# Both halves of the first transposed input in one DMA queue: a fused attention and expert layer on one core

## The chip, the cores and the metric

The kernel runs on one core of one Trainium2 chip. The metric is the device time of an execution in microseconds (us); lower is better. All work in this layer is float32, or pairs of rounded parts that stand for it.

## The reference

The input is x of 2 x 512 x 256. First comes causal self-attention with 16 heads of 16, then a residual and a LayerNorm, then a mixture of 8 experts of which each token uses 2, then another residual and LayerNorm.

```python
q, k, v = x @ Wq.T, x @ Wk.T, x @ Wv.T              # 16 heads of 16
attn = softmax(causal(q @ k.T / 4)); out = (attn @ v) @ Wp.T
x = layernorm(x + out)
coeff = the two best of softmax(x @ router_w.T), scaled to sum to 1
h = silu(x @ gate_w.T) * (x @ up_w.T)               # 8 experts of 96
x = layernorm(x + sum over experts of coeff * (h @ down_w.T))
```

## The kernel before

The two batch rows (b = 0, 1) of 512 tokens go through the layer in turn, overlapped by one list of steps, PLAN_TEXT, that every engine walks in the same order and of which each engine does its own. A step is written NAME.g.u. There is no scheduler at run time: an engine does its steps in list order and waits on semaphores in between, so a wait on TensorE holds up all that follows on TensorE.

The opening is what the change touches. Before any step, TensorE runs 7 bf16 matmuls on a cleared tile (L692). Then it walks the list, which begins, as far as TensorE is concerned, with PJ.0.0, PJ.0.2, PJ.0.3, PJ.0.1, PJ.0.4, PJ.1.4, PJ.1.0 and so on. A step PJ.g.u is one half (k = u mod 2) of one of four projections (n = u div 2) for batch row g; two halves accumulate in one PSUM bank. It multiplies a 128 x 128 block of the projection weights wqk (tile early) by 512 columns of the transposed input xT (tile early too) at L709, in float32. The trace has two weight loads and two matmul records for each such step. At L697 to L702 the step waits for its data:

- wqk[:, 0], 256 KB, for n = 0 and 1 (PJ.g.0 to PJ.g.3); wqk[:, 1], 256 KB, for n = 2 and 3;
- for g = 0: xT half k = 0 or k = 1 of the first batch row, 256 KB each, by the step's own k; this is "the first transposed input" of the title;
- for g = 1: xT of the second batch row, 512 KB in one transfer.

After the projections of a head group ScalarE rounds the result to qk (PH, L427), VectorE makes the rest (PL, L552), and GpSimd sends three DMAs (FI.g.u, L299) that lay the parts out in the tile stack. The first scores (S1.0.0, L740) wait for these three. The value projection (VP, L722) needs wv, 256 KB; its first step in list order is VP.1.0.

The loads are issued from two queues. SyncE's (L305 to L312): xT half 0, wv, xT of the second batch row, the router weights, x of the first row, wp, x of the second row, the down-projection weights. ScalarE's (L420 to L422): wqk[:, 0], xT half 1, wqk[:, 1]. In the profile's DMA table the first queue is q1, the second q10; GpSimd's is q0. After its loads SyncE sends only small rows of maxima (NE, ND, L319) and the output.

Of the kernel before, what the change touches and what calls it, by code (L numbers as in the profile page):

```python
# [14 lines left out]
B, S, D = 2, 512, 256  # L15
H, HD = 16, 16
KC = D // P
# [147 lines left out]
def layer_kernel(nc, xT_d, x_d, wqk_d, wv_d, wp_d, wr_d, wgu_d, wd_d, out_d):  # L165
    with ExitStack() as ctx:
# [3 lines left out]
        def sem(name):  # L170
            return ctx.enter_context(nc.semaphore(name))

        early = sb("early", [P, 14 * 256])
        xT = early[:, 0:KC * B * S].rearrange("p (k n) -> p k n", k=KC)
# [69 lines left out]
        ld_xT = [sem(n) for n in ("ld_xT0_k0", "ld_xT0_k1", "ld_xT1")]  # L244
# [20 lines left out]
        def after(eng, name, a, b):  # L265

            eng.wait_ge(done[name], COUNT[name, a, b])
# [34 lines left out]

        @block.sync
        def _(sp):
            sp.dma_start(xT[:, 0, 0:S], xT_d[:, 0, 0:S]).then_inc(ld_xT[0], 16)  # L305
            sp.dma_start(wv[:, :, :], wv_d).then_inc(ld_wv, 16)
            sp.dma_start(xT[:, :, S:2 * S], xT_d[:, :, S:2 * S]).then_inc(ld_xT[KC], 16)
            sp.dma_start(wr_raw[:, :, :], wr_d).then_inc(ld_wr, 16)
            sp.dma_start(x[:, 0:NT, :], x_d[:, 0:NT, :]).then_inc(ld_x[0], 16)
            sp.dma_start(wp[:, :, :], wp_d).then_inc(ld_wp, 16)  # L310
            sp.dma_start(x[:, NT:2 * NT, :], x_d[:, NT:2 * NT, :]).then_inc(ld_x[1], 16)
            sp.dma_start(wd_raw[:, :, :], wd_d).then_inc(ld_wd, 16)  # L312
            for step, g, u in PLAN:
                if step in ("NE", "ND"):
                    n = 0 if step == "NE" else 1
                    after(sp, ("NH", "NL")[n], g, 0)
                    row = PARTS * n + PARTS - 1
                    for p in range(2):
                        sp.dma_start(stack[g // 2][row:P:HALF, 2 * (g % 2) + p, 1, :].bitcast(F32),  # L319
                                     nm[n][2 * NT * p:2 * NT * p + 2 * NT, :].bitcast(F32)).then_inc(nm_in[n], 16)  # L320
                elif step == "OU":
                    t = g * NT + 2 * u
                    after(sp, "LZ", g, u)
                    sp.dma_start(out_d[:, t:t + 2, :], x[:, t:t + 2, :]).then_inc(stored, 16)
            sp.wait_ge(stored, 16 * B * NT // 2)
# [92 lines left out]
        @block.scalar  # L418
        def _(act):
            act.dma_start(wqk[:, 0], wqk_d[:, 0]).then_inc(ld_wqk[0], 16)  # L420
            act.dma_start(xT[:, 1, 0:S], xT_d[:, 1, 0:S]).then_inc(ld_xT[1], 16)
            act.dma_start(wqk[:, 1], wqk_d[:, 1]).then_inc(ld_wqk[1], 16)  # L422
            for step, g, u in PLAN:
                if step == "PH":
# [51 lines left out]
                elif step == "GH":  # L476
# [5 lines left out]
                    k, cols = u // 6, slice(u % 6 * D, u % 6 * D + D)  # L482
# [448 lines left out]
```

## Time and profile before

| | us |
|---|---|
| median of three runs | 181.42 |
| the three runs | 181.52, 181.42, 179.83 |
| profiled execution, its own time | 178.43 |
| span of the profiled execution, first to last instruction | 176.7 |

The profiled execution lies below all three timed runs; 1.73 us of its time lie outside the span. Rows that begin with two numbers are a start and a duration in us from the span's start. PEld is TensorE's weight load, PE its matmul; SPq and ACTq are SyncE's and ScalarE's instruction queues, where the issue of a DMA is seen. What stands in square brackets is how long the engine sat idle before the row and what released it. Of a DMA the tables give the time from its issue to its landing; adding that to the start of its issue gives the moment of landing.

### The profile page before, as it was taken

How to read it: one execution, taken by the hardware profiler on the slowest of the kernel's cores; microseconds unless marked ns; L12 is line 12 of the kernel's file. 1: busy time of each engine (PE TensorE's matmuls, PEld its weight loads, DVE VectorE, ACT ScalarE, POOL GpSimd, SP SyncE). 2: the span in 40 equal slices, each digit the busy share in tenths (PEclk: the TensorE clock that was granted, in tenths of full speed). 3: DMA queues.
4: the chain of work that ended last, by engine and by line, in shares of the span. 5: the costliest groups of instructions: out<-in, count | busy, mean ns of one | idle time of the engine just before them, and what ended most of it. 6: DMA issues, size and time to landing. Idle time of an engine off the chain costs nothing.

```text
span 176.7 us, 3158 instructions
## 1 busy us (share of the span) xinstructions
PE 161.5 (91%) x1187; PEld 106.9 (61%) x1187; DVE 120.3 (68%) x246; ACT 79.0 (45%) x124; POOL 77.8 (44%) x121
## 2 busy tenths in 40 slices
PE   7699999888889999999889999999999699999960
PEld 2343677554555555675457655688796476778950
DVE  6625999899686787969858624454951566768384
ACT  2025131666777677893288586350135121322100
POOL 6853971058694458996431914640520020030011
PEclk9999999999999999999999999999999999999998
DMA  4999630314659300000000000000000000000033
GB/s 94 368 419 365 249 114 4 121 61 92 213 204 303 101 6 4 0 4 1 3 0 5 3 0 0 4 0 0 6 0 0 0 0 4 0 0 0 0 119 119
DMA packets 4765, 13.17 MB, mean 75 GB/s; under 512 B 784, under 2 KB 1040, under 8 KB 4752
## 3 DMA queue, kind: packets, MB, share of 16 engines
q0 software_dynamic: 2144, 7.87, 13.2%
q1 hardware_dynamic: 2176, 4.33, 6.8%
q10 hardware_dynamic: 432, 0.79, 1.3%
q8 instruction: 9, 0.15, 0.4%
q14 instruction: 4, 0.03, 0.1%
HBM read 5.51 MB, written 1.05 MB: 37 GB/s over the span
## 4 chain that ended last, share of the span: by engine, by line
PE 76%; DVE 11%; DMA 6%; ACT 3%; issue 2%; POOL 0%; DVEq 0%; SPq 0%
PE unit L862 18%; PE unit L892 10%; PE bank L788 8%; PE unit L740 6%; PE unit L772 5%; PE bank L722 4%; PE bank L709 4%; PE unit L709 4%; DVE mx L565 3%; DMA stack<-nm_lo 3%; PE bank L813 3%; DMA early<-wqk_dram 3%; PE bank L873 3%; PE unit L751 2%; PE bank L862 2%
## 5 line engine op out<-in xcount | busy, mean ns | idle before, releaser
L565 DVE TENSOR_REDUCE mx<-unit 128x2 f32<-128x1024 f32 (+3 forms) x56 | 48.8, 912 | 8.2 <-PE unit L751 8.0
L862 PE MATMUL unit<-stack,qk 128*128 128x512 f32 x126 | 35.1, 407 | 1.6 <-DVE early L645 1.4
L447 ACT ACTIVATE pt<-unit 128x1024 f32<-128x1024 f32 x32 | 31.9, 1025 | 6.1 <-PE unit L772 6.1
L365 POOL TENSOR_SCALAR_AFFINE_SELECT pt<-pt 128x512 f32<-128x512 f32 x32 | 20.4, 655 | 24.9 <-ACT pt L447 23.9
L862 PEld LDWEIGHTS unit<-stack,qk 128*128 128x128 f32 x126 | 21.9, 188 | 8.2 <-issue 4.0
L740 PE MATMUL unit<-stack 64*128 64x512 f32 (+3 forms) x128 | 18.8, 356 | 2.0 <-ACT pt L447 1.4
L358 POOL TENSOR_TENSOR rstd<-var_eps,minus_half 128x2 f32<-128x2 f32 x8 | 5.7, 717 | 31.8 <-DVE var_eps L530 31.7
L772 PE MATMUL unit<-stack 64*128 64x512 f32 (+3 forms) x128 | 18.4, 359 | 0.9 <-ACT pt L450 0.5
L788 PE MATMUL bank<-pt,vv 128*32 128x512 f32 (+3 forms) x256 | 18.9, 436 | 0.0
L892 PE MATMUL unit<-stack 128*128 128x256 f32 x120 | 16.8, 288 | 0.0
L299 POOL DMA_DIRECT2D stack<-qk x18 | 11.9, 730 | 10.6 <-ACT qk L427 5.8
L892 PEld LDWEIGHTS unit<-stack 128*128 128x128 f32 x120 | 15.4, 190 | 1.4 <-issue 1.0
L740 PEld LDWEIGHTS unit<-stack 64*128 64x128 f32 x128 | 10.5, 185 | 8.1 <-issue 2.7
L772 PEld LDWEIGHTS unit<-stack 64*128 64x128 f32 x128 | 10.1, 185 | 6.5 <-issue 4.3
L788 PEld LDWEIGHTS bank<-pt,vv 128*32 128x32 f32 x256 | 7.2, 109 | 9.5 <-issue 9.1
L653 DVE SCALAR_TENSOR_TENSOR early<-bank,early 128x512 f32<-128x512 f32 x12 | 8.3, 689 | 6.7 <-PE bank L873 6.7
L645 DVE TENSOR_TENSOR early<-unit,early 128x512 f32<-128x512 f32 x12 | 8.2, 686 | 6.4 <-PE unit L862 6.4
L751 PE MATMUL unit<-mask,ident_b 64*128 64x128 bf16 (+2 forms) x160 | 12.4, 232 | 0.0
L373 POOL TENSOR_TENSOR qk<-early,qk 128x256 fp32r<-128x256 f32 x12 | 8.6, 733 | 4.3 <-ACT qk L483 3.3
L381 POOL TENSOR_TENSOR stack<-early,stack 128x512 fp32r<-128x512 f32 x5 | 6.5, 1296 | 7.2 <-ACT stack L509 7.2
L509 ACT CAST stack<-early 128x512 fp32r<-128x512 f32 x10 | 6.2, 620 | 7.1 <-DVE early L653 7.1
L709 PE MATMUL unit<-early 128*128 128x512 f32 x16 | 7.3, 599 | 1.6 <-DMA early<-wqk_dram 1.6
(110 smaller groups left out, 236.0 us busy)
## 6 DMA issues: line engine op xcount, KB each, us to landing
stack<-qk POOLq DMA_DIRECT2D x12, 256.0 KB, 4.0
stack<-qk POOLq DMA_DIRECT2D x6, 512.0 KB, 4.8
early<-wgu_dram POOLq DMA_DIRECT2D x4, 384.0 KB, 4.7
x<-x_dram SPq DMA_DIRECT2D x2, 512.0 KB, 8.0
out_dram<-x SPq DMA_DIRECT2D x4, 256.0 KB, 2.2
wd_raw<-wd_dram SPq DMA_DIRECT2D x1, 768.0 KB, 9.6
early<-wqk_dram ACTq DMA_DIRECT2D x2, 256.0 KB, 5.9
early<-xT_dram SPq DMA_DIRECT2D x1, 512.0 KB, 7.6
```

The costliest lines, as they stand in the source:

```text
L299: pool.dma_start(stack[2 * b + c][n:P:PARTS, heads, :, :].bitcast(F32), src.bitcast(F32)).then_inc(filled[g], 16)
L365: nc.gpsimd.affine_select(out=v, in_=v, compare_op=ALU.is_ge, fill=0.0, base=0, pattern=[[0, QH], [1, P]], channel_multiplier=-1).then_inc ...
L373: nc.gpsimd.tensor_tensor(gu_lo[:, k, cols], gu_raw[:, k, cols], gu_hi[:, k, cols].bitcast(F32), ALU.subtract).then_inc(done["GL"], 1)
L447: nc.scalar.activation(p[:, :, u % 2, PT_AT[u]:PT_AT[u] + 512], scores[:, :, :], ACT.Exp, scale=SCALE).then_inc(done["EX"], 1)
L565: last = nc.vector.tensor_reduce(to, src, axis=AX.X, op=ALU.max)
L709: nc.tensor.matmul(dst[:, :], wqk[:, n // 2, n % 2, k, :], xT[:, k, g * S:g * S + S], start=(k == 0), stop=(k == KC - 1)).then_inc(done["P ...
L740: nc.tensor.matmul(scores[:, a, to:to + w], stack[g // 2][rows, h, 1, t * P:t * P + P], stack[g // 2][rows, h, 0, 0:w], start=(to == 0), s ...
L751: last = nc.tensor.matmul(diag, ident_b[rows, n, :], moving, start=False, stop=(n == 1), skip_group_check=True)
L772: last = nc.tensor.matmul(scores[:, a, to:to + w], stack[g // 2][rows, h, 0, j * P:j * P + P], stack[g // 2][rows, h, 1, j * P:S], start=T ...
L788: last = nc.tensor.matmul(pv_bank[32 * h:32 * h + VW, j * P:S], vv[:, g // NQ * NT + j, g % NQ * QH + h, :], pt[:, g % 2, 2 * (h % 2) + h ...
L862: last = nc.tensor.matmul(dst[:, :], w[:, k, col:col + P], x1T[:, part, b, k, :], start=(k == 0 and w is gu_lo), stop=(k == KC - 1 and w i ...
L892: last = nc.tensor.matmul(y_bank[b][u][:, t % 2 * D:t % 2 * D + D], h_hl[c][:, part, t * P:t * P + P], wd_hl[:, w, c, :], start=(c == 0 an ...
```

## The change

The load of xT half 1 of the first batch row leaves ScalarE's queue, where it was second of three, and becomes second in SyncE's, between half 0 and wv. Sizes, destinations, semaphores and waits of all other code stay the same.

```diff
         @block.sync
         def _(sp):
-            sp.dma_start(xT[:, 0, 0:S], xT_d[:, 0, 0:S]).then_inc(ld_xT[0], 16)
+            for k in range(KC):
+                sp.dma_start(xT[:, k, 0:S], xT_d[:, k, 0:S]).then_inc(ld_xT[k], 16)
             sp.dma_start(wv[:, :, :], wv_d).then_inc(ld_wv, 16)
             sp.dma_start(xT[:, :, S:2 * S], xT_d[:, :, S:2 * S]).then_inc(ld_xT[KC], 16)
...
         @block.scalar
         def _(act):
             act.dma_start(wqk[:, 0], wqk_d[:, 0]).then_inc(ld_wqk[0], 16)
-            act.dma_start(xT[:, 1, 0:S], xT_d[:, 1, 0:S]).then_inc(ld_xT[1], 16)
             act.dma_start(wqk[:, 1], wqk_d[:, 1]).then_inc(ld_wqk[1], 16)
```

## Rows read from the trace of the kernel before

**Rows 1.** The page's first line.

```profile
span 176.7 us, 3158 instructions
```

**Rows 2.** Busy time by stretch: stretch, length, five engines, granted clock, DMA share, GB/s.

```profile
4.42:6.01 1.59, 0.00 (x0) 0.00 (x0) 1.22 (x2) 0.00 (x0) 1.59 (x1) 1.00 0.98 326
6.01:17.37 11.36, 11.36 (x26) 4.86 (x26) 5.00 (x7) 3.41 (x6) 5.89 (x9) 1.00 1.03 398
```

**Rows 3.** The chain that ended last, in order of time, its opening.

```profile
0.79 5.18 DMA early<-wqk_dram
...
6.01 4.56 PE unit L709 x10
...
17.44 0.44 PE unit L740 x2
```

**Rows 4.** Timeline from 0 to 22 us: the DMA issues that the change touches.

```profile
0.79 0.40 ACTq L420 DMA_DIRECT2D early<-wqk_dram  x1
0.80 0.39 SPq L305 DMA_DIRECT2D early<-xT_dram  x1
...
1.22 0.46 ACTq L421 DMA_DIRECT2D early<-xT_dram  x1
...
1.25 0.41 SPq L306 DMA_DIRECT2D early<-wv_dram  x1
...
1.69 0.67 SPq L307 DMA_DIRECT2D early<-xT_dram  x1
1.71 0.45 ACTq L422 DMA_DIRECT2D early<-wqk_dram  x1
```

**Rows 5.** The same timeline: the instructions that use what those transfers bring.

```profile
6.01 4.56 PE L709 MATMUL unit<-early 128*128 128x512 f32 x10 [1.60 <-DMA early<-wqk_dram]
...
7.41 0.19 PEld L709 LDWEIGHTS unit<-early 128*128 128x128 f32 x1 [0.24 <-DMA early<-xT_dram]
...
8.89 0.58 ACT L427 CAST qk<-unit 128x512 fp32r<-128x512 f32 x1 [5.42 <-PE unit L709]
9.12 0.19 PEld L709 LDWEIGHTS unit<-early 128*128 128x128 f32 x1 [0.24 <-issue]
...
9.98 0.19 PEld L709 LDWEIGHTS bank<-early 128*128 128x128 f32 x1 [0.24 <-issue]
...
17.37 0.19 PEld L740 LDWEIGHTS unit<-stack 64*128 64x128 f32 x2 [0.76 <-DMA stack<-qk]
...
19.78 0.62 PEld L722 LDWEIGHTS bank<-early 128*128 128x128 f32 x3 [0.24 <-issue]
```

**Rows 6.** DMA issues from 0.7 to 1.0 us: size, us from issue to landing.

```profile
early<-wqk_dram ACTq DMA_DIRECT2D x1, 256.0 KB, 5.2
early<-xT_dram SPq DMA_DIRECT2D x1, 256.0 KB, 5.0
```

**Rows 7.** DMA issues, whole run: the two second transfers of the queues.

```profile
early<-xT_dram ACTq DMA_DIRECT2D x1, 256.0 KB, 6.0
early<-wv_dram SPq DMA_DIRECT2D x1, 256.0 KB, 5.6
```

**Rows 8.** DMA issues from 1.705 to 1.8 us.

```profile
early<-xT_dram SPq DMA_DIRECT2D x1, 512.0 KB, 7.6
early<-wqk_dram ACTq DMA_DIRECT2D x1, 256.0 KB, 6.6
```

**Rows 9.** DMA queues, 7.22 to 8.4 us: packets, MB, share of 16 engines.

```profile
q1 hardware_dynamic: 289, 0.45, 101.5%
q10 hardware_dynamic: 22, 0.03, 6.2%
```

**Rows 10.** DMA in all and by queue, 8.4 to 9.4 us.

```profile
DMA packets 193, 0.42 MB, mean 420 GB/s; under 512 B 80, under 2 KB 80, under 8 KB 193
...
q1 hardware_dynamic: 193, 0.42, 106.8%
```

**Rows 11.** Tile stack on GpSimd, 11.9 to 12.4 us: issues (ns), time to landing.

```profile
L299 POOL DMA_DIRECT2D stack<-qk x2: 616/649/682, 11.8 to 12.3; - x2
...
DMA to landing us min/median/max: 3.9/4.1/4.2
```

**Rows 12.** SyncE's timeline: the first issue after the loads.

```profile
26.14 1.20 SPq L319 DMA_DIRECT2D stack<-nm_hi  x2
```

## The prediction

> **What bounds the kernel now.** I read the chain of waits first, because it says which wait ended last in the stage that the change touches. The reader is to see that the chain starts with the transfer of the first projection weights, wqk[:, 0], 5.18 us long, that TensorE's projections follow at 6.01 us, and that it is still on TensorE when the first scores begin at 17.44 us [rows 3]. The busy time by stretch says the same from the other side: from 4.42 us, where the warm-up matmuls end, to 6.01 us TensorE does nothing; from 6.01 to 17.37 us it is busy for 11.36 of 11.36 us, at the full granted clock (1.00, the 2.4 GHz level) [rows 2]. So until the scores begin only two things can shorten the opening: an earlier first matmul, or fewer matmuls. The change removes no matmul. The third view is the timeline beside the DMA table: what each transfer's landing is, and when TensorE asks for it. Landing is issue start plus time to landing [rows 4, 6 to 8]; the first use is the first weight load of the step that waits for it [rows 5]:
>
> - wqk[:, 0]: 0.79 + 5.18 = 5.97, and xT half 0: 0.80 + 5.0 = 5.8; first use 6.01. No slack: these two set the start.
> - xT half 1: 1.22 + 6.0 = 7.2; first use 7.41 (PJ.0.3, whose row names this transfer as its releaser). The idle time before that weight load, 0.24 us, is the same as before the loads that waited for nothing, as at 9.12 and 9.98. It costs nothing; slack 0.2.
> - wqk[:, 1]: 1.71 + 6.6 = 8.3; first use 9.12 (PJ.0.4, the ninth weight load); slack 0.8.
> - xT of the second row: 1.69 + 7.6 = 9.3; first use 9.98 (PJ.1.4, the first load that goes with a bank in place of a unit); slack 0.7.
> - wv: 1.25 + 5.6 = 6.85; first use after 19 us (19.78 is the first grouped row of it); slack over 12.
>
> Only the first line is on the path, and the change does not touch it: both transfers stay first in their queues.
>
> **The change part by part.** I sum against the profiled execution, 178.43 us, of which the span is 176.7 [rows 1].
>
> ScalarE's queue: one issue of 0.46 us goes, and wqk[:, 1] is issued at about 1.22 in place of 1.71 [rows 4]. ScalarE's own first work is at 8.89 after 5.42 us of idling for TensorE [rows 5], so the shorter queue gives it nothing. wqk[:, 1] takes the place that xT half 1 had and should land when that did, at 7.2 in place of 8.3; its slack grows from 0.8 to 1.9. Worth 0.
>
> xT half 1: it takes wv's place, second in SyncE's queue, issued at 1.25, and by wv's row lands at 6.85 in place of 7.2 [rows 4, 7]. It was in time and is in time by 0.55 now. Worth 0. Bounds: if it kept ScalarE's place of 7.2 it would still be in time; if it came 0.37 later than that (the distance between the two second transfers, 7.22 - 6.85), 7.6 against 7.41, it would cost 0.2.
>
> SyncE's queue: one issue more, 0.39 to 0.41 us with the gap to the next 0.45, so wv and the seven other loads are issued 0.45 later. wv then lands somewhere between 7.2 and 9.3 and has until after 19: 0. The loads behind (router weights, x, wp, x, down weights) feed steps late in the list, and the first issue of SyncE after them comes at 26.14 [rows 12], so the queue itself absorbs 0.45 with 20 us to spare: 0.
>
> xT of the second row is the one moved step with a price. Bound below: 9.3 as now. The bytes to be moved up to its landing are the same five transfers of 256 KB and this one, whatever the queue, and the DMA engines are full: in the stretch from 7.22 to 8.4 ScalarE's queue is down to 0.03 MB and SyncE's alone takes 101.5% of the 16 engines' time [rows 9]; from 8.4 to 9.4 SyncE's queue alone moves 0.42 MB at 420 GB/s [rows 10]. One queue fills the engines, so what SyncE's queue gains in bytes it makes up when ScalarE's empties a transfer earlier. Bound above: SyncE's queue keeps the pace that it had beside ScalarE's, 256 KB from 5.8 to 6.85, that is 1.05 us for the transfer put ahead; 9.3 + 1.05 = 10.35 against 9.98, a stall of 0.37 on TensorE, with every projection behind it. I take 0, by rows 9 and 10, which are nearest: they show the very queue and transfer. A mere shift by the issue, 0.45, gives 9.75, still 0.2 ahead of its use.
>
> On that term the Trainium skill can be weighed against the trace. Its page "DMA: Bandwidth & Descriptors", section "Specifications", gives an HBM limit of about 358 GB/s per core; the trace has 420 in rows 10, so the measurement decides. By the page's rate, an estimate: the 3.4 us from 5.97 to 9.4 would stretch by 398/358 to about 3.8, and with the issue 0.45 later xT of the second row would come near 10.1, a stall of some 0.2 and a time 0.2 above the sum.
>
> The first pair: same queue places, same issue times, so 0. Its neighbours in the other queue change only from the second place on (half 1 beside wqk[:, 1], where wv was beside half 1). Nothing in the trace of before shows such a neighbour's effect, so I bound it: not before the warm-up's end, 1.60 us earlier [rows 5]; later by no more than 0.37, the distance by which the second pair differ. I take 0, since rows 6 show the first pair landing 0.17 apart with different neighbours already.
>
> The fills: GpSimd issues the third piece for the first scores at 12.3, and it lands 4.2 later, at 16.5 [rows 11], while SyncE's bulk loads are still in the same engines. The weight loads of L709 come every 0.43 us; the one at 17.37 is released by this DMA by the profile [rows 5], but the TensorE matmul before it ends at 17.44 by the chain. If the bulk drains 0.45 later and takes half of the engines, a fill lands about 0.2 later, 16.7, still ahead: 0, and 0.2 if that cover is gone.
>
> Sum: 0. From -1.6 (first pair) to +0.8 (0.37 for the second row, 0.37 for the first pair; the two others hide in the same stall).
>
> **The rivals.**
>
> Faster: the opening is worse in the timed runs than in the profiled one. These lie 1.4 to 3.1 us above 178.43, and if late loads are the reason, the slack of 0.2 of xT half 1 is the first to go. Then the new order pulls it in by 0.35 and wqk[:, 1] by 1.1, and a first pair that lands sooner can give up to 1.6. Against it: no row shows that wait. Price -0.35 to -1.6: 179.8 to 181.0 on the median.
>
> Slower: xT of the second row comes late, because 768 KB now stand ahead of its end in one queue beside its own bytes. It decides from a delay of 0.7 us on; at the bound of 10.35 TensorE stands 0.37 at PJ.1.4, and with the first pair late too 0.75: 181.8 to 182.2. Against it: rows 9 and 10. To cost over 1% (1.8 us) it would have to land after 11.8, for which no row speaks.
> By the Trainium skill's page "DMA: Bandwidth & Descriptors", section "Issuing engines are not separate DMA queues", more than one issuing engine saves only issue time; undoing that costs here the 0.45 that the sum already hides.
>
> It does not do what it says: the two queues share all engines, xT half 1 lands at 7.2 or later from SyncE's queue as well, and nothing waits for it: 181.4, as in the forecast.
>
> **How the numbers follow.** Forecast of no effect 0.57; it does not do what it says, same time, 0.14; faster rival 0.17; slower rival 0.12. The profiled execution should again have about 178.4. The timed median of before is 181.42, but one of its three runs is 179.83 and the profiled one lower still, so a new median of the same work lies more probably under 181.42 than over it: 181.2. The range takes the faster rival down to 179.4 and the slower one up to 182.3. About 1% (1.8 us) is what a measurement of this kernel can tell from no change, since its own three runs spread by 0.9%. Of the faster rival about two thirds could pass 1% together with that spread, of the slower one half: faster 0.12, same 0.82, slower 0.06.
>
> **What would show it.** In the changed kernel's trace the first L709 matmul again starts near 6.0, released by wqk; xT half 1 lands near 6.85 and wqk[:, 1] near 7.2; the weight loads of L709 keep their distance of 0.43 through PJ.1.4; xT of the second row lands before PJ.1.4 asks for it; the first scores begin near 17.4. I am wrong if the first matmul moves by over 0.4 us either way, if TensorE has idle time between it and the scores, or if the fills land later than the projections end.

## The result, and the profile after

| | median, us | executions | lowest, highest |
|---|---|---|---|
| changed | 180.72 | 12 | 180.12, 181.70 |
| before, beside it | 180.16 | 12 | 178.52, 181.68 |

Ratio of changed to before: 1.0074, 95% interval 1.0040 to 1.0108: slower by 0.7%, where no effect was forecast. The ratio leaves out executions over 1.5% above the fastest of the same kernel, which by that rule are the four of before from 181.26 up and none of the changed kernel: by plain means that lifts it from 1.0025 (180.82 against 180.37, all 12 of each) to 1.0056 (180.82 against 179.82). Two later measurements of the same changed kernel gave 1.0008 (0.9961 to 1.0055) and 0.9975 (0.9935 to 1.0016). So the first question is where the profiled execution of the changed kernel lost its 2.0 us of span (178.7 against 176.7), and the second, whether the changed lines did that.

The page's first line and the opening of the chain in order of time (start, us, what), of the changed kernel, against [rows 1] and [rows 3]:

```profile
span 178.7 us, 3158 instructions
...
0.79 5.11 DMA early<-wqk_dram
...
5.94 6.54 PE unit L709 x10
12.48 3.43 PE bank L709 x8
...
19.34 0.43 PE unit L740 x2
```

The first projection starts 0.07 us sooner than before. The ten matmuls that took 4.56 us take 6.54, and the first scores start at 19.34 where they started at 17.44: of the 2.0 us of span, 1.9 are there by the first scores, and this one line of the chain, 1.98 us longer, holds them all. Nothing waits in it. The timeline shows how, against [rows 4] and [rows 5]:

```profile
0.79 0.86 SPq L306 DMA_DIRECT2D early<-xT_dram  x2
...
1.22 0.46 ACTq L422 DMA_DIRECT2D early<-wqk_dram  x1
1.24 3.17 PE L692 MATMUL unit<-pt 128*128 128x512 bf16 x7 [1.24 <-DVE pt L544]
...
1.69 0.43 SPq L307 DMA_DIRECT2D early<-wv_dram  x1
...
2.17 0.67 SPq L308 DMA_DIRECT2D early<-xT_dram  x1
...
5.94 6.54 PE L709 MATMUL unit<-early 128*128 128x512 f32 x10 [1.53 <-DMA early<-wqk_dram]
6.96 0.34 PEld L709 LDWEIGHTS unit<-early 128*128 128x128 f32 x1 [0.52 <-issue]
7.81 0.34 PEld L709 LDWEIGHTS unit<-early 128*128 128x128 f32 x1 [0.52 <-issue]
...
9.52 0.34 PEld L709 LDWEIGHTS unit<-early 128*128 128x128 f32 x1 [0.52 <-issue]
10.17 0.19 PEld L709 LDWEIGHTS unit<-early 128*128 128x128 f32 x1 [0.32 <-issue]
10.60 0.19 PEld L709 LDWEIGHTS unit<-early 128*128 128x128 f32 x1 [0.24 <-issue]
```

Until 10 us the weight loads are 0.85 us apart and take 0.34 us each; from 10.17 on they are 0.43 apart and take 0.19, as they did from the start in the kernel before. No row between them names a DMA as releaser. One shape of instruction, at 0.34 us and 0.85 us apart up to 10 us and at 0.19 and 0.43 from there on: that is half the rate and then the full one, and I read it as the engine at half its clock. The row that should say so does not. Busy time by stretch (columns as in [rows 2]):

```profile
5.94:10.00 4.06, 4.06 (x5) 1.85 (x6) 1.67 (x1) 0.00 (x0) 2.19 (x3) 1.00 1.05 390
10.00:12.50 2.50, 2.50 (x7) 1.13 (x6) 0.23 (x1) 1.17 (x2) 0.00 (x0) 1.00 1.06 426
```

The granted clock reads 1.00, the 2.4 GHz level, in both stretches, though the first has five matmul starts in 4.06 us and the second seven in 2.50. That the clock is the cause is therefore read from durations and spacing here, and from the experiments with the warm-up below, not from the clock's own row. The Trainium skill's page "TensorE: Matmul & The Clock Gate", Part 1, has the rule: the array starts at 1.2 GHz, sustained matmul work lets it up to 2.4, and the moment of that differs between runs of one kernel; it also warns that the clock's own trace events can be unreliable. Both agree with the rows here: half the rate until about 10 us, and a granted clock of 1.00 over it.

The loads did move. Time to landing, changed kernel, whole run; the first of the two wqk transfers took 5.1 and the second 6.6:

```profile
early<-wqk_dram ACTq DMA_DIRECT2D x2, 256.0 KB, 5.8
early<-xT_dram SPq DMA_DIRECT2D x2, 256.0 KB, 5.5
early<-xT_dram SPq DMA_DIRECT2D x1, 512.0 KB, 7.6
early<-wv_dram SPq DMA_DIRECT2D x1, 256.0 KB, 6.8
```

Of the two xT halves the first took 4.9 and the second 6.0. Landings by issue plus time: wqk[:, 1] 1.22 + 6.6 = 7.8 (8.3 before), xT half 1 about 1.24 + 6.0 = 7.2 (7.2 before), wv 8.5 (6.85), xT of the second row 2.17 + 7.6 = 9.8 (9.3).

### The profile page after: what moved, and what is told of

It reads as the page before. It is cut to its first block, busy times and chain, and to the rows that moved or that the text cites. A ratio compares the mean times of both kernels' runs of the same rounds, so it can differ in the third digit from the quotient of the medians.

```text
span 178.7 us, 3158 instructions
## 1 busy us (share of the span) xinstructions
PE 164.0 (92%) x1187; PEld 107.7 (60%) x1187; DVE 120.2 (67%) x246; ACT 79.0 (44%) x124; POOL 78.0 (44%) x121
## 4 chain that ended last, share of the span: by engine, by line
PE 76%; DVE 11%; DMA 6%; ACT 2%; issue 2%; POOL 0%; DVEq 0%; SPq 0%
PE unit L862 17%; PE unit L892 10%; PE bank L788 8%; PE unit L740 6%; PE unit L709 5%; PE unit L772 5%; PE bank L722 4%; DVE mx L565 4%; PE bank L709 4%; PE bank L813 3%; DMA stack<-nm_lo 3%; DMA early<-wqk_dram 3%; PE bank L873 3%; PE unit L751 2%; PE bank L862 2%
## 5 line engine op out<-in xcount | busy, mean ns | idle before, releaser
L299 POOL DMA_DIRECT2D stack<-qk x18 | 11.9, 732 | 12.5 <-ACT qk L427 7.7
L751 PE MATMUL unit<-mask,ident_b 64*128 64x128 bf16 (+2 forms) x160 | 12.4, 232 | 0.0
L709 PE MATMUL unit<-early 128*128 128x512 f32 x16 | 9.3, 733 | 1.5 <-DMA early<-wqk_dram 1.5
```

Of the source, the lines that this page charges most:

```text
L299: pool.dma_start(stack[2 * b + c][n:P:PARTS, heads, :, :].bitcast(F32), src.bitcast(F32)).then_inc(filled[g], 16)
L709: nc.tensor.matmul(dst[:, :], wqk[:, n // 2, n % 2, k, :], xT[:, k, g * S:g * S + S], start=(k == 0), stop=(k == KC - 1)).then_inc(done["P ...
L751: last = nc.tensor.matmul(diag, ident_b[rows, n, :], moving, start=False, stop=(n == 1), skip_group_check=True)
```

## The experiments

All times below stand beside executions of the kernel before on the same chip. Theory A: the opening's clock rises at a moment that differs from execution to execution, whatever the order of the loads. Theory B, the rival: the new order costs the 0.7%.

**The changed kernel again, and the kernel before as if new.** No edit.

> Theory A, the clock's moment: the 2.0 us by which the changed kernel's span was longer come from TensorE's opening alone. Its weight loads of L709 came every 0.86 us in place of 0.43 until about 10.0 us, and that moment falls differently from one execution to the next, whatever the order of the loads. A new execution of the same changed kernel may show fast loads from 6.0 on (span near 176.7), slow ones until 10 (178.7), or something between, and its times spread over 178.5 to 180.7. Theory B, the load order: the changed order itself costs 0.4 to 1.1 per cent, in this run as in the last; the opening is slow again, until 9.5 us or later, and the ratio to before lies at 1.004 to 1.011.

Measured: median 180.13 (178.39 to 180.72), ratio 1.0008 (0.9961 to 1.0055), span of the profiled execution 176.8. Its opening, timeline:

```profile
6.12 4.56 PE L709 MATMUL unit<-early 128*128 128x512 f32 x10 [1.71 <-DMA early<-wqk_dram]
6.66 0.19 PEld L709 LDWEIGHTS unit<-early 128*128 128x128 f32 x1 [0.24 <-issue]
...
10.09 0.19 PEld L709 LDWEIGHTS bank<-early 128*128 128x128 f32 x1 [0.24 <-issue]
```

> The kernel before itself, run as if it were a new one: what a ratio between identical programs looks like. Theory A: 1.000 within 0.004 at best, and its trace may show the slow opening that the changed kernel's showed (weight loads of L709 0.86 us apart until 8 to 10 us). Theory B: 1.000, and the opening is fast from 6.0 us on, as in the trace of before.

Measured: median 180.05 (178.22 to 180.63), ratio 0.9998 (0.9949 to 1.0046), span 178.6. Its opening, timeline:

```profile
5.84 6.71 PE L709 MATMUL unit<-early 128*128 128x512 f32 x10 [1.43 <-DMA early<-wqk_dram]
6.86 0.34 PEld L709 LDWEIGHTS unit<-early 128*128 128x128 f32 x1 [0.52 <-issue]
...
9.42 0.34 PEld L709 LDWEIGHTS unit<-early 128*128 128x128 f32 x1 [0.52 <-issue]
10.25 0.19 PEld L709 LDWEIGHTS unit<-early 128*128 128x128 f32 x1 [0.49 <-issue]
```

The two traces have changed places: this time the changed kernel opens at the full rate and the kernel before at half. That alone ends theory B as an account of the 2.0 us. The times show the same. The executions fall into three groups with gaps between them:

| executions near | 178.4 | 180.3 | 181.5 |
|---|---|---|---|
| before, all measurements (135) | 42 | 80 | 13 |
| changed, all three measurements (36) | 12 | 19 | 5 |
| changed, first measurement (12) | 0 | 8 | 4 |
| before beside it (12) | 1 | 7 | 4 |

The shares are alike, 31, 59 and 10% against 33, 53 and 14%. The first measurement was unlike all others, for both kernels: 1 of its 24 executions in the lowest group and 8 in the highest, against 53 and 10 of the other 147. That is more than chance would give, and what was different is not shown. Part of its ratio comes from the highest group, as said with the result; most of the rest comes from the one execution of before near 178.4 and from the middle group, where the changed kernel's 8 have a mean of 180.45 and the 7 of before 180.00. That is as far as plain means go, 1.0056 of the 1.0074. Over all measurements the means are 178.45 and 178.43 in the lowest group, 180.42 (19 executions) and 180.20 (80) in the middle one. That last 0.22 us is three times its standard error (0.07), so a price of 0.1% in executions of the middle group is not excluded; the runs with another warm-up, next, do not show it.

**A longer warm-up, both kernels.**

```diff
-WARM = 7
+WARM = 11
```

> Kernel before with 11 warm-up matmuls in place of 7, so that TensorE is busy until about 6.0 us in place of 4.4. Theory A: the clock rises earlier, before or soon after the first projection: the slow weight loads end by 8 us at the latest, span 176.6 to 177.7, time 178.4 to 179.4, that is 0.3 to 0.8 per cent under before. Theory B makes no claim on it beyond that the order decides: no gain, 180 us.

> Changed kernel with 11 warm-up matmuls in place of 7. Theory A: the same time as the kernel before with 11 (within 0.3 per cent), since the two differ only in the loads. Theory B: still 0.4 to 1.1 per cent slower than the kernel before with 11, that is 0.7 to 1.9 us.

Measured: before with 11, median 178.42 (178.28 to 178.88), ratio to before 0.9957 (0.9924 to 0.9990); changed with 11, median 178.50 (178.36 to 178.97), ratio 0.9960 (0.9928 to 0.9992). All 24 executions are in the lowest group. Two further runs, on other chips, repeat both:

> The kernel before with 11 warm-up matmuls once more, beside the one above on the same chip. Theory A: all executions in one group, 178.2 to 178.9, median near 178.4, while the kernel before, run beside it, again falls into groups near 178.4 and 180.3.

> The changed kernel with 11 warm-up matmuls once more. Theory A: 178.3 to 179.0 in every execution, median within 0.15 us of 178.45, the two medians of the kernel before with 11 being 178.42 and 178.49. If the order has a small price of its own that the groups hid, it shows here as 0.1 us or more over these.

Measured: before with 11, median 178.49 (178.28 to 178.98), ratio 0.9941 (0.9904 to 0.9979); changed with 11, median 178.48 (178.35 to 178.77), ratio 0.9929 (0.9903 to 0.9955). Over both runs the means are 178.56 (24 executions, before with 11) and 178.55 (23, changed with 11): with the groups out of the way the change is worth 0.01 us, with a standard error of 0.06. The ratios to before depend on how its own executions fell into three groups; medians against medians the longer warm-up is worth about 1.5 us, 0.8%. The trace of before with 11 warm-up matmuls, second run, caught the rise itself, timeline of the weight loads:

```profile
5.06 0.15 PEld L692 LDWEIGHTS unit<-pt 128*128 128x128 bf16 x1 [0.28 <-issue]
6.01 0.50 PEld L709 LDWEIGHTS unit<-early 128*128 128x128 f32 x2 [0.80 <-DMA early<-wqk_dram]
7.03 0.28 PEld L709 LDWEIGHTS unit<-early 128*128 128x128 f32 x1 [0.52 <-issue]
7.55 0.19 PEld L709 LDWEIGHTS unit<-early 128*128 128x128 f32 x1 [0.24 <-issue]
```

Here the rate doubles near 7.2 us and not near 10, and the span is 177.2. In the three other traces with 11, the projections run at the full rate from the start (spans 176.6 to 176.8), and there the rise shows in the warm-up itself. Its 11 matmuls, in the first run of before with 11 and in this second one:

```profile
1.24 4.03 PE L692 MATMUL unit<-pt 128*128 128x512 bf16 x11 [1.24 <-DVE pt L544]
...
1.24 4.88 PE L692 MATMUL unit<-pt 128*128 128x512 bf16 x11 [1.24 <-DVE pt L544]
```

Seven take 3.17 us in every trace with 7, and four more at the same pace of 0.43 us make the 4.88; in the first run the last ones went faster.

**Hardly any warm-up, both kernels.**

```diff
-WARM = 7
+WARM = 1
```

> Kernel before with 1 warm-up matmul in place of 7. Theory A (the clock's moment, set by how much TensorE did ahead of the first projection): without the warm-up no execution opens fast; the weight loads of L709 are 0.86 us apart from 6.0 us to about 10 us or later in all of them, and the times lie between 179.8 and 181.8, with none of the group near 178.4 that the kernel before has now. The rival, that the 2 us come and go with something else than TensorE's clock (a late DMA, the host), expects the same two groups, near 178.4 and near 180.3, as with 7.

> Changed kernel with 1 warm-up matmul. Theory A: the same times as the kernel before with 1, within 0.3 per cent. The theory that the order of the loads has its own price: 0.4 to 1.1 per cent (0.7 to 2 us) slower than the kernel before with 1.

Measured: before with 1, median 180.58 (179.91 to 181.54), ratio 1.0046 (1.0012 to 1.0080); changed with 1, median 180.39 (179.91 to 181.15), ratio 1.0032 (1.0001 to 1.0062). None of the 24 executions is in the lowest group. The change is if anything 0.2 us ahead. The first projections in their traces, before with 1 and changed with 1:

```profile
6.02 6.37 PE L709 MATMUL unit<-early 128*128 128x512 f32 x10 [4.17 <-DMA early<-wqk_dram]
...
5.97 6.95 PE L709 MATMUL unit<-early 128*128 128x512 f32 x10 [4.12 <-DMA early<-wqk_dram]
```

By their weight loads the rate doubles at about 9.7 and 10.8 us; the spans are 178.5 and 179.2. That is a check on sizes: the ten matmuls take 1.81 and 2.39 us over the 4.56 of the full rate, and that on a span of 176.7 gives 178.5 and 179.1.

**Where the slack of the second row's input ends.** On top of 11 warm-up matmuls in the changed kernel:

```diff
-            sp.dma_start(xT[:, :, S:2 * S], xT_d[:, :, S:2 * S]).then_inc(ld_xT[KC], 16)
             sp.dma_start(wr_raw[:, :, :], wr_d).then_inc(ld_wr, 16)
             sp.dma_start(x[:, 0:NT, :], x_d[:, 0:NT, :]).then_inc(ld_x[0], 16)
+            sp.dma_start(xT[:, :, S:2 * S], xT_d[:, :, S:2 * S]).then_inc(ld_xT[KC], 16)
```

> Changed kernel with 11 warm-up matmuls, and the transposed input of the second batch row issued behind wv, the router weights and x of the first row in place of ahead of them, so that 520 KB more lie ahead of it in SyncE's queue. At 415 GB/s these take 1.25 us, so it lands near 11.0 where it landed near 9.7, and its first weight load wants it at 9.9 to 10.0. If the slack of the opening is as the prediction reads it, TensorE stands about 1.0 us there and the time is 1.0 us longer than with 11 warm-up matmuls alone: 179.5. If transfers share the engines so that order in one queue matters little, it stays at 178.5.

Measured: median 178.63 (178.56 to 178.74), ratio 0.9898 (0.9861 to 0.9935): 0.1 to 0.2 us over the medians with 11, not 1.0. Timeline:

```profile
3.17 0.67 SPq L310 DMA_DIRECT2D early<-xT_dram  x1
...
5.82 4.56 PE L709 MATMUL unit<-early 128*128 128x512 f32 x10 [0.50 <-DMA early<-wqk_dram]
...
9.36 0.19 PEld L709 LDWEIGHTS unit<-early 128*128 128x128 f32 x1 [0.24 <-issue]
10.49 0.30 PEld L709 LDWEIGHTS bank<-early 128*128 128x128 f32 x2 [0.94 <-issue]
10.52 3.67 PE L709 MATMUL bank<-early 128*128 128x512 f32 x8
```

The transfer landed at 3.17 + 7.2 = 10.4, not 11.0. The weight load that waits for it comes 0.70 late (10.49 where the spacing of 0.43 would put 9.79). By the matmuls' ends TensorE hardly stands, 10.38 to 10.52, but those ends are modelled, and the chain says more. The chain of this run, then that of the changed kernel with 11 alone, first run:

```profile
3.17 7.21 DMA early<-xT_dram
10.38 0.14 issue
10.52 3.67 PE bank L709 x8
...
17.62 0.44 PE unit L740 x2
...
5.93 4.56 PE unit L709 x10
...
17.36 0.44 PE unit L740 x2
```

The transfer is on the path. From the first projection to the first scores it is 17.62 - 5.82 = 11.80 us here and 17.36 - 5.93 = 11.43 there: of a landing 0.59 after its load's turn (10.38 against 9.79), 0.37 us reached TensorE and 0.22 was absorbed. The times show less of it because in this trace the first projection starts sooner, at 5.82 against 5.93 to 6.10 in the traces with 11 alone.

**Does the first pair's landing depend on what is queued behind it?** Two variants of the changed kernel; both also put the second row's input ahead of wv. In the first (11 warm-up matmuls) SyncE waits for the first pair before it issues anything behind the xT halves; in the second (10) the second row's input is issued at once, and wv and the rest wait:

```diff
+            sp.wait_ge(ld_xT[0], 16)
+            sp.wait_ge(ld_wqk[0], 16)
+            sp.dma_start(xT[:, :, S:2 * S], xT_d[:, :, S:2 * S]).then_inc(ld_xT[KC], 16)
             sp.dma_start(wv[:, :, :], wv_d).then_inc(ld_wv, 16)
-            sp.dma_start(xT[:, :, S:2 * S], xT_d[:, :, S:2 * S]).then_inc(ld_xT[KC], 16)
```

```diff
+            sp.dma_start(xT[:, :, S:2 * S], xT_d[:, :, S:2 * S]).then_inc(ld_xT[KC], 16)
+            sp.wait_ge(ld_xT[0], 16)
+            sp.wait_ge(ld_wqk[0], 16)
             sp.dma_start(wv[:, :, :], wv_d).then_inc(ld_wv, 16)
-            sp.dma_start(xT[:, :, S:2 * S], xT_d[:, :, S:2 * S]).then_inc(ld_xT[KC], 16)
```

> Changed kernel with 11 warm-up matmuls, in which SyncE waits for the landing of the first half of xT and of the first projection weights before it issues anything behind the second half of xT; the transposed input of the second row is then first. This tells whether the first pair's landing depends on the transfers queued behind it. As the prediction has it (neighbours further back do not matter) the first projection starts at 5.9 to 6.1 us as before, xT of the second row lands near 11 us (issued at 6.0, 5 us), and TensorE stands about 1 us at PJ.1.4: 179.4. If the transfers behind take bandwidth from the first pair, the first projection starts 0.5 us or more earlier.

Measured: median 180.22 (179.53 to 183.91), ratio 1.0041 (0.9990 to 1.0092), span 178.2. Timeline (line numbers are two higher from L309 on):

```profile
5.43 0.67 SPq L309 DMA_DIRECT2D early<-xT_dram  x1
...
5.67 4.45 PE L711 MATMUL unit<-early 128*128 128x512 f32 x10
10.30 3.67 PE L711 MATMUL bank<-early 128*128 128x512 f32 x8 [0.18 <-DMA early<-xT_dram]
...
18.89 0.51 PE L742 MATMUL unit<-stack 64*128 64x512 f32 x2 [1.49 <-DMA stack<-qk]
```

> Changed kernel with 10 warm-up matmuls, the transposed input of the second row ahead of wv, and SyncE waiting for the landing of the first pair before it issues wv and the loads behind it (which TensorE first wants at 20 us or later). If the transfers behind the first pair hold its landing back, by up to the 0.5 us seen when all of them were held, the first projection starts at 5.5 to 5.8 us and, as the second row's input stays early and the fills meet the same bulk, the time is 178.0 to 178.3. If only the transfers right behind the first pair count, it starts at 5.9 to 6.0 as with 11 warm-up matmuls alone: 178.4 to 178.5. It goes wrong if the bulk now meets the fills: a wait of the first scores for the tile stack, and 178.8 or more.

Measured: median 180.56 (179.97 to 184.06), ratio 1.0067 (1.0018 to 1.0116), span 178.6. Timeline:

```profile
6.06 5.11 PE L711 MATMUL unit<-early 128*128 128x512 f32 x10 [0.36 <-DMA early<-wqk_dram]
6.09 0.33 SPq L310 DMA_DIRECT2D early<-wv_dram  x1
...
19.37 0.50 PE L742 MATMUL unit<-stack 64*128 64x512 f32 x2 [1.34 <-DMA stack<-qk]
```

With all of it held, SyncE goes on at 5.43, so the first pair had landed 0.4 us or more sooner than in any trace without the hold (first projections at 5.82 to 6.12), and the first projection starts as soon as the warm-up ends. With the second row's input not held it lands at 6.0 as ever. One trace of each does not settle which transfer it is that costs the first pair its 0.4 us. What both show is the price on the other side: the bulk loads then run beside the fills, the chains have these fill transfers, where the third piece of [rows 11] took 4.2, and TensorE stands 1.49 and 1.34 us at the first scores:

```profile
11.87 6.98 DMA stack<-qk
...
12.91 6.41 DMA stack<-qk
```

In the second variant 0.55 us more come from its opening, where the ten matmuls take 5.11 us in place of 4.56: with 10 warm-up matmuls this trace still had the low rate at first. The third outcome foreseen for the second variant, bulk against fills, came.

**The changed kernel a third time.** No edit.

> The changed kernel a third time. Theory A: its executions fall into the same groups as those of the kernel before beside it, near 178.4, near 180.3 and near 181.4, and the ratio's interval takes in 1. Theory B, the load order: 1.004 or more, as in the first measurement.

Measured: median 178.55 (178.29 to 181.46), ratio 0.9975 (0.9935 to 1.0016), span 176.6; 7, 4 and 1 executions in the three groups. Beside it the kernel before had a median of 179.94 with 5, 17 and 0. By medians alone the change would now be 0.8% faster, by as little right as it was slower the first time.

## Why the prediction was right or wrong

- **The forecast of no effect** holds for the change itself: 0.01 us (standard error 0.06) between the means with 11 warm-up matmuls, ratios of 1.0008 and 0.9975 without. It did not hold for the first measurement, 1.0074, and the prediction had no case that could have told of it: it took the 0.9% among three executions as noise about one value, and not as the distance between groups. That its 181.2 lay near the 180.72 measured is luck: its base, 181.42, came from the highest group. Its signs of the weight loads' distance (0.43; it was 0.85) and of the first scores (near 17.4; they came at 19.34) failed, while none of the ways that it named to be wrong occurred.
- **The step that failed** is in the first part: "from 6.01 to 17.37 us it is busy for 11.36 of 11.36 us, at the full granted clock", and from that "until the scores begin only two things can shorten the opening: an earlier first matmul, or fewer matmuls". The rate of the opening was taken as a property of the kernel. It is one of an execution: with 7 warm-up matmuls, by their times, 42 of 135 executions of the kernel before open at it, and the profiled one did too. A third thing shortens the opening, the moment at which the rate doubles: 6.54 us for the ten matmuls in place of 4.56 in the changed kernel's trace, and up to 2.5 us in the spans seen. The granted clock could not have told, since it read 1.00 at half the rate as well. That the profiled execution lay 1.4 to 3.1 us under all three timed runs was noted and put down, as a rival, to late loads; for the run of 179.83 it was this, by its group, while the two near 181.5 are of the group whose cause stays open.
- **ScalarE's queue and SyncE's delay**: 0 as said. wv and the second row's input are issued 0.44 and 0.48 later, not 0.45, and the last load 0.72. wqk[:, 1] lands at 7.8, not 7.2, and is in time by more than before.
- **xT half 1**: predicted at 6.85 by wv's row, measured 7.2, as from the other queue and as the rival "it does not do what it says" had it. One trace does not decide between them: in the six traces with the new order and nothing else of the loads changed it lands at 6.7 to 7.3. At the full rate it cost nothing in either order.
- **xT of the second row**: I took 9.3 and gave 9.75 for a mere shift by the issue. It lands at 9.8, and in six traces of the new order at 9.5 to 10.0 against 9.2 to 9.4 in five of the old, so a shift near that of the issue was right and the argument that the saturated engines make it up was wrong. It is still in time: in the changed kernel's full-rate opening the weight load comes at 10.09, for a landing at 9.8. The slower rival's price, 0.37 for a landing at 10.35 against 9.98, counted every bit of lateness to the weight load; with the 0.22 us absorbed in the late variant it would be some 0.15, an estimate from that one trace.
- **The first pair**: unmoved by the exchange (5.94 against 6.01, and 5.84 to 6.12 over all traces of either order), as said. That what is queued behind it does not matter at all is not so, by the one trace with everything held.
- **The fills**: 0 as said, for this change. The price if the cover is gone, 0.2 for bulk loads 0.45 later, was not met in any run; with wv and all behind it some 4.4 us later it was 1.3 to 1.5 us.

## What to carry to other kernels

Before explaining a difference of 1% in a kernel that starts TensorE from rest, look at the times of all executions: groups with gaps between them mean that something beside the program differs, and two kernels are compared within a group or with that something removed. Read TensorE's rate from the spacing of equal weight loads in the opening, since the granted clock can read 1.00 over a stretch at half the rate. Make the warm-up long enough to end close to the first real matmul: four matmuls more on an idle engine were worth 1.5 us of the median here, to both kernels, and the reordering of the loads nothing that could be told from 0.

## What was not expected of the hardware

The kernel before and the changed kernel, each with 11 warm-up matmuls in place of 7, are the versions that beat both: medians 178.42 to 178.50 in four runs. With 7 the warm-up ends at 4.42 us, all of it at the low rate in each of five traces (3.17 us), and TensorE rests for 1.4 to 1.7 us; then the opening is at the full rate from the first projection (three traces) or at half of it up to about 10 us (two), so in the three the rise fell into the rest. With 1 it is never at the full rate from the start (by their times none of 24), with 11 it is in all 47 executions by their times, but for up to 1.2 us of low rate seen in one trace. With 11 the rest before the first projection was still up to 0.83 us; whether the longer work or the shorter rest does it, no run here separates. What the third group near 181.5 is stays open: no trace of one was had. Its executions with 7 list a mean granted clock of 0.989 or 0.990 where the others of the two kernels have 0.994 to 0.997; but with 11 warm-up matmuls the same reading stands beside times of 178.3, so it does not carry the price by itself.
